# A router stage in steps of sixteen tiles, with its small work done for four tiles at once

## The edit

Stage 4 is written anew. The loop holds 16 tiles, and lags go up to 16 steps. `x1` itself is turned and multiplied by `switch_w`, of which each row's mean is taken off beforehand; the logits are scaled by the row's rstd afterwards, and the bias is added on DVE for four tiles at once. Layernorm factors, choice of expert, ranks and slots are computed for four tiles in one instruction each. All rows of `out` are stored in plain rows by ACT, which also stores `x1`; POOL keeps the scatter of tokens. `bp` goes in as one product with two rows in place of two with one, and the product with `Wp` alternates between two banks. In stage 3 the stash of edge rows is issued by ACT in place of SP, and queries have four buffers in place of two. After stage 4, the token list is read by rows and turned on PE. The second softmax over edges does with one mask array in place of two.

```diff
-def in_step(eng, count, unroll, stages, before_loop=None, chain=None, links=0):
+def in_step(eng, count, unroll, stages, chain=None, links=0, lead=1):
...
-    for n in range(unroll):
-        step(0, n, n)
-    trips = count // unroll - 1
...
+        step(0, n % unroll, n)
+    trips = count // unroll - lead
     with eng.Fori(0, trips) as i:
...
-            step(i + 1, r, None)
...
-            def stash_edges(t, i, j):
-                sp.wait_ge(g2_load[j], i * 32 + 32)
-                sp.sem_inc(sp_settled, 1)
-                sp.dma_start(edge_y_table[bass.ds(t * ROWS, ROWS), :],
-                             g2[:, j, :, :].rearrange("p r d -> p (r d)")).then_inc(g2_stash[j], 16)
...
+            def load_tile(q, r):
+                t = q * RING + r
+                if not isinstance(t, int) or t >= 8:
+                    sp.wait_ge(y_exp, t - 7)
                     sp.sem_inc(sp_settled, 1)
-                    sp.wait_ge(x1_set, t - (G - 2))
+                    sp.wait_ge(b_added, q * (2 * RING) + (2 * r - 14))
                     sp.sem_inc(sp_settled, 1)
-                for d, s_, done in ((q_in, q_table, q4_load), (x_in, x, x4_load), (y_in, y2_table, y4_load)):
+                    sp.wait_ge(o_set, t - 7)
+                    sp.sem_inc(sp_settled, 1)
+                if not isinstance(t, int) or t >= RING:
+                    sp.wait_ge(x1_set, t - (RING - 3))
...
+                for d, s_ in ((y_in[:, r % 8, :], y2_table), (q_in[:, r % 8, :], q_table), (x_in[:, r, :], x)):
                     for a, b in ROW_PARTS:
-                        sp.dma_start(d[a:b, r, :], s_[bass.ds(t * ROWS + a, b - a), :]).then_inc(done[r], 16)
...
-            def store_x1(q, r):
...
-                sp.sem_inc(sp_settled, 1)
-                for a, b in ROW_PARTS:
-                    sp.dma_start(x1_table[bass.ds((q * G + r) * ROWS + a, b - a), :], x1row[a:b, r, :]).then_inc(x1_store[r], 16)
-
-            in_step(sp, MACROS * SUBS, G, [(load_nodes, 0), (store_x1, 4)])
...
+            in_step(sp, MACROS * SUBS, RING, [(load_tile, 0)])
...
+            def add_q(q, r):
+                pool.wait_ge(num_out, q * RING + (r + 2))
+                nc.gpsimd.tensor_tensor(attn[:, r % 4, :], attn[:, r % 4, :], q_in[:, r % 8, :], ALU.add).then_inc(o_set, 1)
...
+            def send_tokens(q, r):
+                b, k = r // QUAD % 2, r % QUAD
+                pool.wait_ge(slot_set, q * (RING // QUAD) + (r // QUAD + 1))
                 settle()
-                nc.gpsimd.tensor_tensor(x_in[:, r, :], x_in[:, r, :], y_in[:, r, :], ALU.add).then_inc(b_added, 1)
-
...
-            def send_tokens(q, r):
-                t, j = q * G + r, r % 2
-                pool.wait_ge(orow_set, t + (G + 1))
-                if not isinstance(t, int) or t:
-
-                    for store in (tok_store, orow_store):
-                        pool.wait_ge(store[1 - j], q * 32 + 16 * ((r + 1) // 2))
-                pool.sem_inc(row_free, 1)
-                pool.indirect_dma_start(token_of_slot, bass.IndirectOffsetOnAxis(slot_i[:, j:j + 1].bitcast(U32), 0),
-                                        token_i[:, j:j + 1], None, bounds_check=P * SL - 1, oob_is_err=False)\
-                    .then_inc(tok_store[j], 16)
-                pool.indirect_dma_start(out, bass.IndirectOffsetOnAxis(row_i[:, j:j + 1].bitcast(U32), 0), orow[:, j, :],
-                                        None, bounds_check=N - 1, oob_is_err=False).then_inc(orow_store[j], 16)
-
-            in_step(pool, NT, G, [(add_biases, 0), (start_rstd, 2), (send_tokens, 4), (add_q, 0)])
...
+            in_step(pool, NT, RING, [(add_q, 3), (start_rstds, 10), (add_biases, 0), (send_tokens, 16)])
...
+            def store_q(t, k):
                 act.wait_ge(snorm_q, t + 1)
-                act.dma_start(q_table[bass.ds(t * ROWS, ROWS), :], qbuf[:, b, :]).then_inc(q_store[b], 16)
+                act.dma_start(q_table[bass.ds(t * ROWS, ROWS), :], qbuf[:, k, :]).then_inc(q_store[k], 16)
+
+            def stash_edges(i, u):
+                t, j = i * SUBS + u // 2, u // 2 % 2
+                act.wait_ge(g2_load[j], i * 64 + (32 * (u // 4) + 32))
+                act.dma_start(edge_y_table[bass.ds(t * ROWS, ROWS), :],
+                              g2[:, j, :, :].rearrange("p r d -> p (r d)")).then_inc(g2_stash[j], 16)
...
                     if n == 0 and not (isinstance(t, int) and t == 0):
-                        store_q(t - 1, 1 - b)
+                        store_q(t - 1, (u - 1) % 4)
+                    if n == 0 and u % 2 == 0 and (not isinstance(i, int) or i < LOGIT_PAIRS):
+                        stash_edges(i, u)
...
-            def normalise(q, r):
-                act.wait_ge(ln4_set, q * G + (r + 1))
-                nc.scalar.activation(xf[:, r, :], x1row[:, r, 0:D], ACT.Identity, bias=x1row[:, r, D + 1:D + 2],
-                                     scale=x1row[:, r, D:D + 1]).then_inc(xf_set, 1)
...
+            def x1_turned(q, r):
+                act.wait_ge(x1t_bank, q * RING + (r + 1))
+                nc.scalar.activation(x1T[:, r % 2, :, :], groups(banks[5][:, 0:MACRO], DC), ACT.Copy).then_inc(x1t_out, 1)
...
+            def store_x1(q, r):
+                if r % QUAD:
+                    return
+                act.wait_ge(meta_set, q * (RING // QUAD) + (r // QUAD + 1))
+                rows = x1_table[bass.ds((q * RING + r) * ROWS, QUAD * ROWS), :].rearrange("(s p) d -> p s d", p=ROWS)
+                for a, b in ROW_PARTS:
+                    act.dma_start(rows[a:b], x1row[a:b, r:r + QUAD, :]).then_inc(x1_store[r // QUAD], 16)
 
             def dropped_row(q, r):
 
-                act.wait_ge(row_set, q * G + (r + 1))
-                nc.scalar.activation(orow[:, r % 2, :], x1row[:, r, 0:D], ACT.Identity, bias=drop_line[:, r % 2, 1:2],
-                                     scale=drop_line[:, r % 2, 0:1]).then_inc(orow_set, 1)
-
-            in_step(act, NT, G, [(q_high, 0), (xf_out, 3), (o_high, 1), (exp_router, 3), (dropped_row, 4), (log_sum, 1), (normalise, 2)],
-                    chain=chain, links=2 * G)
+                b, k = r // QUAD % 2, r % QUAD
+                act.wait_ge(meta_set, q * (RING // QUAD) + (r // QUAD + 1))
+                if k == 0:
+                    act.wait_ge(orow_store[b], q * 64 + 32 * (r // 8 + 1))
+                nc.scalar.activation(orow[:, r % 8, :], x1row[:, r, 0:D], ACT.Identity, bias=drop_line[:, b, k, 1:2],
+                                     scale=drop_line[:, b, k, 0:1]).then_inc(orow_set, 1)
+                if k == QUAD - 1:
+                    act.wait_ge(orow_set, q * RING + (r + 9))
+                    rows = out[bass.ds((q * RING + (r - k)) * ROWS, QUAD * ROWS), :].rearrange("(s p) d -> p s d", p=ROWS)
+                    for lo, hi in ROW_PARTS:
+                        act.dma_start(rows[lo:hi], orow[lo:hi, b * QUAD:(b + 1) * QUAD, :]).then_inc(orow_store[b], 16)
+
+            in_step(act, NT, RING, [(o_high, 4), (q_high, 1), (x1_turned, 7), (sum_exp, 1), (log_sums, 5), (exp_router, 12),
+                                    (dropped_row, 15), (store_x1, 15)])
+            for j in range(RING // QUAD):
+                act.wait_ge(x1_store[j], 32 * (NT // RING + 1))
+            for j in range(2):
+                act.wait_ge(orow_store[j], 32 * (NT // (2 * QUAD) + 1))
             phase_end(act, 4)
...
-                    if n:
-                        dve.wait_ge(q_store[b], i * 64 + (16 * (u // 2) + 16))
-                    elif not isinstance(t, int) or t >= 2:
+                    k = u % 4 if n else b
+                    if n and (not isinstance(t, int) or t >= 4):
+                        dve.wait_ge(q_store[k], i * 32 + (16 * (u // 4)))
...
+            def residual(q, r):
+                t = q * RING + r
+                dve.wait_ge(b_added, q * (2 * RING) + (2 * r + 2))
+                dve.wait_ge(x1_store[r // QUAD], q * 32 + 32)
+                if not isinstance(t, int) or t >= RING:
+                    dve.wait_ge(orow_set, t - 7)
+                dve.wait_ge(mix_bank, t + 1)
+                nc.vector.scalar_tensor_tensor(out=x1row[:, r, 0:D], in0=banks[(4, 7)[r % 2]][0:ROWS, :],
+                                               scalar=y_neg_lse[:, r:r + 1], in1=x_in[:, r, :],
+                                               op0=ALU.add, op1=ALU.add).then_inc(x1_set, 1)
...
+            def x1_variances(q, r):
+                if r % QUAD:
+                    return
+                b = r // QUAD % 2
...
+                    last = nc.vector.bn_aggr(mv4[:, b, k, :], stats4[:, b, k, :])
+                chain.link(last)
+                nc.vector.tensor_scalar(veps4[:, b, :], mv4[:, b, :, 1], EPS, None, ALU.add).then_inc(v4_set, 1)
+
...
+            def take_logits(q, r):
+                if r % QUAD:
+                    return
+                dve.wait_ge(rt_bank, q * RING + (r + QUAD))
```

(162 more changed lines are left out.)

430 lines of the change are left out of this document (186 added, 244 removed).

## The program it belongs to

```
xn  = layernorm(x)
x1  = x + log_softmax(gat(relu(gat(xn)))) + mix(xn)
mix = (q @ context / (q . k_sum) + q) @ Wp.T + bp     # q, k: softmax over 64 channels of each of 8 heads
f   = layernorm(x1)
p   = softmax(f @ switch_w.T + switch_b)              # 16 experts
expert = argmax(p);  pos = rank of the row among the rows of its expert
out = x1 + where(pos < capacity, f @ expert_w[expert].T + expert_b[expert], f) * max(p)
```

## Baseline

| what | value |
|---|---|
| median of three runs | 3658.92 us (3658.15 to 3661.32) |
| the profiled execution: time, span | 3670.73 us, 3669.0 us |
| mean granted TensorE clock in it | 0.911 |
| busy: PE, PEld, DVE, ACT, POOL | 90%, 72%, 56%, 37%, 51% of the span |
| chain that ended last, by engine | PE 56%, issue 13%, POOL 12%, DMA 8%, DVE 7%, ACT 3% |
| the same, two lines of it | stash of edge rows to its table 3%, store of queries 2% |
| POOL scatter of tokens (L1181), 80 times | 1235 ns each |
| stage 4, waits of PE for POOL's addition of q (L2293) | 77.7 us of 850 us |
| stage 4, waits of POOL ahead of the scatter of tokens (L1181) | 117.2 us, 76 times |

### Profiler output for the unedited kernel

How to read it: one execution, slowest core, us unless ns; L and a number is a source line. 1 busy time by engine, 2 the same in 40 slices (tenths; PEclk the granted TensorE clock), 3 DMA queues, 4 the chain that set the end, 5 groups by cost and what they waited for, 6 DMA issues and landing times.

```text
span 3669.0 us, 54227 instructions
## 1 busy us (share of the span) xinstructions
PE 3292.0 (90%) x15610; PEld 2650.0 (72%) x15610; DVE 2055.2 (56%) x5824; ACT 1369.8 (37%) x3309; POOL 1882.8 (51%) x1625
## 2 busy tenths in 40 slices
PE   6999999999989997788899877778889889879998
PEld 4777888888868886677677554667777777757887
DVE  6553343344533333566578554467777777755766
ACT  3333333334311111444455333334444444434443
POOL 2664233333424443566678444456666666644554
PEclk9999999999989998899999988877888887779999
DMA  4445554555331212655554444233333333335553
GB/s 153 127 132 130 176 183 163 182 192 192 123 116 58 80 56 48 190 174 176 177 165 140 148 133 132 63 102 92 92 96 93 100 111 105 107 100 171 166 174 126
DMA packets 209540, 481.07 MB, mean 131 GB/s; under 512 B 74324, under 2 KB 74324, under 8 KB 199202
## 3 DMA queue, kind: packets, MB, share of 16 engines
q1 hardware_dynamic: 123070, 361.62, 31.0%
q0 software_dynamic: 64000, 75.93, 7.6%
q10 hardware_dynamic: 22388, 42.53, 4.2%
HBM read 275.48 MB, written 230.40 MB: 138 GB/s over the span
## 4 chain that ended last, share of the span: by engine, by line
PE 56%; issue 13%; POOL 12%; DMA 8%; DVE 7%; ACT 3%; POOLq 0%; SPq 0%; DVEq 0%; ACTq 0%
PE bank L434 16%; PE bank L436 15%; PE bank L435 15%; DMA edge_y_table<-g 3%; DMA q_table<-qbuf 2%; POOL kbuf L1112 2%; POOL kl L1121 1%; POOL k_total L1116 1%; POOL attn L1171 1%; PE bank L2330 1%; DMA xn<-in_x 1%; POOL h1l L968 1%; PE bank L2364 1%; POOL out L1184 1%; DVE rank L1973 1%
## 5 line engine op out<-in xcount | busy, mean ns | idle before, releaser
L968 POOL TENSOR_TENSOR h1l<-relu,h1h 128x500 fp32r<-128x500 f32 x160 | 267.0, 1676 | 328.4 <-ACT h1h L1273 311.2
L434 PE MATMUL bank<-W2h,h1h 128*125 128x512 f32 x640 | 258.6, 404 | 7.4 <-POOL h1l L968 7.4
L434 PE MATMUL bank<-xTh,W1h 128*128 128x500 f32 x640 | 252.8, 395 | 12.7 <-ACT h1h L1273 11.3
L436 PE MATMUL bank<-W2h,h1l 128*125 128x512 f32 x640 | 254.5, 398 | 0.0
L435 PE MATMUL bank<-W2l,h1h 128*125 128x512 f32 x640 | 253.9, 397 | 0.0
L436 PE MATMUL bank<-xTh,W1l 128*128 128x500 f32 x640 | 252.5, 395 | 0.0
L435 PE MATMUL bank<-xTl,W1h 128*128 128x500 f32 x640 | 249.5, 390 | 0.0
L1377 ACT ACTIVATE kbuf<-kbuf,kq_max 125x64 f32<-125x64 f32 x640 | 161.5, 335 | 230.2 <-DVE kq_max L1780 230.0
L1271 ACT ACTIVATE relu<-bank,b_col 128x500 f32<-128x500 f32 x160 | 108.5, 678 | 271.2 <-PE bank L436 228.9
L1112 POOL TENSOR_TENSOR kbuf<-kbuf,kq_rec 125x512 f32<-125x512 f32 x80 | 131.1, 1639 | 144.3 <-DVE kq_rec L1787 143.8
L1377 ACT ACTIVATE qbuf<-qbuf,kq_max 125x64 f32<-125x64 f32 x640 | 161.3, 334 | 58.8 <-DVE kq_max L1780 54.4
(11 more groups left out here) (377 smaller groups left out, 10177.6 us busy)
## 6 DMA issues: line engine op xcount, KB each, us to landing
xt_hi_table<-xTh SPq DMA_DIRECT2D x20, 1000.0 KB
xt_lo_table<-xTl SPq DMA_DIRECT2D x20, 1000.0 KB
y_table<-y2o ACTq DMA_DIRECT2D x80, 250.0 KB
kTh<-xt_hi_table SPq DMA_DIRECT2D x20, 1000.0 KB, 6.9
kTl<-xt_lo_table SPq DMA_DIRECT2D x20, 1000.0 KB, 13.5
q_table<-qbuf ACTq DMA_DIRECT2D x80, 250.0 KB
x_table<-x1row SPq DMA_DIRECT2D x80, 225.8 KB
xn<-in_x SPq DMA_DIRECT2D x20, 896.0 KB
```

The source lines that it names most:

```text
L434: nc.tensor.matmul(out_, ah, bh, start=first and n == 0, stop=False)
L436: last = nc.tensor.matmul(out_, al, bh, start=False, stop=not more and n == len(terms) - 1)
L968: nc.gpsimd.tensor_tensor(h1l[:, f, :], relu[:, f % 2, :], h1h[:, f, :].bitcast(F32), ALU.subtract).then_inc(h_lo, 1)
```

## Measured

Faster: a run takes 7.1% less time than it did.

The changed kernel takes 3398.6 us (median of four runs, 3388.64 to 3403.2) against 3658.53 us: a ratio of 0.9286, 95% interval 0.9264 to 0.9308, or 260 us less. The two profiled executions stand 282 us apart (spans 3669.0 and 3386.9 us), since that of the kernel before took 3670.73 us, 12 over its median, and that of the changed one was its fastest run. By the traces these 282 us lie as follows; stage 3 is taken to end with DVE's copy of the summed context (at 2378.5 and 2326.2 us).

The account below looks back on a forecast made before the run. The prediction took PE, POOL and DVE as near-equal bounds in stage 4 and PE as the bound in stage 3. Its sum was 3659 - 240 (stage 4) + 15 (set-up and drain) - 35 (stage 3) = 3400 us, range 3300 to 3520.

Parts of the forecast that it names:

- its main term: Stage 4: a tile takes 8.0 us in place of 11.0, 640 us for 80 tiles, a gain of 240.
- set-up and drain: Around stage 4: the 16-step pipeline drains more slowly and the router's set-up does a little more, 15 us back.
- PE stands less and so holds its clock: Stage 4: producers at least a step ahead of consumers let PE hold a clock near 0.95, against 0.81.
- The slow stretches: Stage 4: `Wp` products 0.43 us apart in place of 0.24, after PE has stood, mostly for POOL's addition of q.
- PE's work falls by 0.5 us: Stage 4: PE's work at full clock goes from 8.0 us a tile to about 7.5 without the bias products.
- a stand of 1.5 us before each scatter: Stage 4: POOL, one scatter fewer, is busy 5.5 us a tile, about 7 with this wait.
- one of three engines that bound it: Stage 4: PE, POOL and DVE are so near each other that they mesh imperfectly, so 8.0 us a tile.
- DVE drops to 6 to 6.5 us: Stage 4: DVE's need a tile falls from 7.9 us to an estimated 6 to 6.5.
- four query buffers take the wait for stores away: Stage 3: ends DVE's 70 us wait for query stores and PE's 30 behind it; 35 us counted with the stash.
- the stash issued by ACT frees POOL's gathers: Stage 3: the stash moved to ACT frees POOL's gathers; counted within the same 35 us as the buffers.

## Review

### Why the prediction was right, and which of its steps were not

The forecast was 3400 us, within 3300 to 3520; the kernel took 3398.6. The sum was right, and so was its main term; several steps under it were not. That the sum came within 2 us is luck: by the traces stage 3 gave 52 us in place of 35 and set-up and drain cost 7 in place of 15, and the two profiled executions stand 282 us apart where the medians stand 260.

The main cause is in the router stage: its step no longer makes PE stand and lose its clock, and PE has less to do in it. The stretch of the stage's `Wp` products went from 861 to 625 us, 237 us less. PE's busy time times its granted clock gives its work at full clock: 772 x 0.81 = 625 us before, 593 x 0.92 = 545 after. At the clock of after, the old work would have taken 680 us. So the 237 us split into 92 for the clock (772 - 680), 87 for work that PE lost (680 - 593) and 58 for time in which it has nothing to do (90 - 32). This split is an estimate, worked out with mean clocks.

What the runs show of the reason: the changed kernel was run with a tight order, the addition of q a step closer and behind POOL's other pieces, and attend (DVE's division of the attention output) last in DVE's list. With 2.04 us a tile of added DVE work besides, which makes DVE about as busy as in the kernel before (6.9 us a tile against 7.9), its stretch takes 792 us at a clock of 0.80. That is 167 us more than the changed kernel's, with PE's own work unchanged (671 x 0.80 = 537 us). Of these, 89 are time in which PE has nothing to do and 78 the clock; the change had gained 58 and 92 by the same two.

The order alone gave back far less: the whole kernel was 63 us longer with the addition of q drawn close, and 32 us longer when attend was put last as well. Added work alone, 1.35 us a tile of statistics for DVE in the changed kernel's loose order, cost 45 us, and DVE's busy time in the stretch rose by 62. In the tight order DVE had nothing running for 250 of 658 us, and yet 137 us more of busy time made the stretch 134 us longer: there its list lies in the ring in which PE waits. So less work in DVE's list and lags that take that list out of the ring both count.

Two things stay open. The loose order was tried with two added statistics a tile and the tight one with three, so it is not shown how much of the gain needs both at once. And in the kernel before, the addition of q stood behind two scatters in POOL's list: attend had ended 2.1 us earlier on average, and was waited for in 3 of 79 tiles. So what the scatters, DVE's list and the lags each cost there is not shown.

- *PE stands less and so holds its clock; a tile takes 8.0 us, 640 in all, 240 us gained.* Right: 7.9 us a tile and 237 us. It is in part luck, as the prediction had 7.5 us of PE's work at a clock near 0.95, and the trace has 6.9 at 0.92 and 0.4 us of standing. By the Trainium skill (TensorE: Matmul & The Clock Gate, Part 1) the lower clock is the state of rest, which activity lifts; the runs agree, with 0.92 where PE had nothing running for 32 of 625 us, 0.80 where it had nothing running for 121 of 792, and 0.81 in the kernel before, with 90 of 862.
- *The slow stretches came mostly of POOL's addition of q.* It was the largest wait, 77.7 of 90 us, but to take it away was not enough. In the kernel before, moving the addition and attend ahead in their lists removed it, and the kernel became 1.6% slower: PE then waited 61 us for the one-hot rows at the end of DVE's list. That list had grown, with the same pieces, from 624 to 748 us of busy time, so this run does not tell whether the wait was only the last link of a longer ring.
- *PE's work falls by 0.5 us, to 7.5 us a tile at full clock.* Mis-sized: it falls by 1.0, from 7.9 to 6.9 (625 and 545 us over 79 tiles). The matmuls for the logits' bias and the second one for `bp` are gone, and the counts of rows are made for four tiles at once. Which of PE's pieces make up how much was not tried by itself.
- *POOL, with a stand of 1.5 us before each scatter, needs about 7 us a tile and is one of three engines that bound it.* Wrong for the changed kernel: POOL is busy 5.0 us a tile, its unexplained wait ahead of the scatter fell from 118.6 to 12.3 us, and 1.3 us a tile more of POOL work made the kernel 27 us shorter, not longer. In the kernel before, its two scatters did stand ahead of the addition of q for which PE waited.
- *DVE drops to 6 to 6.5 us.* It is busy 7.1 of 7.9 us, and so near the bound itself, since its small instructions stretch while POOL works; with the addition of q drawn close and attend last in its list, the same work took 5.2.
- *Set-up and drain cost 15 us.* About half: 10 us more before the first `Wp` product and 3 less behind the last.
- *In stage 3 four query buffers take the wait for stores away, the stash issued by ACT frees POOL's gathers, and 35 us come of it.* Stage 3 ended 52 us earlier by the traces, and the prediction leaned on the lesser of the two causes. With two query buffers put back alone the kernel took 13 us longer (3410.6 us); with the stash of edge rows put back on SP alone it took 43 us longer (3443.9 us). In SP's list the stash stood behind the loads of the stage; POOL waited 77.3 us for it in the kernel before, and in the run with it put back PE waited 28.7 us for POOL. The wait for stores was the one that the row of PE showed, not the dearest.

### What to carry to other kernels

In a software pipeline whose engines wait for each other within a step, the engine that PE waits for last can be the end of a ring; find out behind which list each of its pieces stands. Here a tight order cost 32 to 63 us, added DVE work in the loose order 45, and a tight order with added DVE work 171. Judge a stretch in which PE is busy by its granted clock too: 90% busy at 0.81 hid about 1.9 us a tile (92 us of clock and 58 of standing). To learn which engine binds, add work to it in the order in question: here adding to POOL cost nothing in the loose order, while added DVE time showed nearly whole, 54 of 62 us there and 134 of 137 in the tight one. Take the added time from the trace and not from the edit: 108 us of statistics made DVE busy for only 62 us more, and moving two pieces in the kernel before made it busy for 124 us more.

### What had not been expected of the hardware

Small DVE instructions can last as long as POOL has work. A conversion of four elements a partition took 3.44 us in the changed kernel, and ended when POOL paused for 0.18 us; two additions that POOL began after it ran ahead of it. The start and length in us of four instructions of its timeline:

```profile
2601.01 3.44 DVE L2016 CAST token_i<-rowid 125x4 int32<-125x4 f32 x1
2601.86 1.29 POOL L1141 TENSOR_TENSOR attn<-attn,q_in 125x512 f32<-125x512 f32 x1
...
2603.11 1.30 POOL L1153 TENSOR_TENSOR y_in<-y_in,b_bc 125x512 f32<-125x512 f32 x1
...
2604.58 1.28 POOL L1156 TENSOR_TENSOR x_in<-x_in,y_in 125x512 f32<-125x512 f32 x1 [0.18 <-POOL y_in L1153]
```

With attend last in DVE's list, the same instruction fell where POOL had nothing to do:

```profile
2702.71 0.17 DVE L2016 CAST token_i<-rowid 125x4 int32<-125x4 f32 x1
```

Over 2370 to 2990 us of the changed kernel, by form (busy us, mean ns, then the idle time before), a sum of two inputs from SBUF that ran beside POOL's work stretched, and one with an input from a PSUM bank did not:

```profile
L1981 DVE TENSOR_TENSOR logit<-logit,sb_bc 125x64 f32<-125x64 f32 x18 | 16.6, 921 | 0.0
...
L1972 DVE TENSOR_TENSOR rank<-bank,used 125x64 f32<-125x64 f32 x18 | 3.9, 215 | 0.6 <-PE bank L2359 0.6
```

The Trainium skill (SBUF — State Buffer, Who interferes with whom) says that the two engines share a pair of ports that one instruction holds whole, and names these kinds: conversions, and sums of two inputs in SBUF while GpSimd reads. The trace agrees for both. In the kernel before, the same shows at an instruction on 16 elements a partition with two inputs in SBUF (L1973): 2.49 us beside two POOL additions, 0.16 us where POOL had nothing running. That the added POOL work made the kernel shorter goes with this: the same conversion took 588 ns on average there, 1557 ns without, DVE was busy 538 us in place of 559, and the stretch took 605 us in place of 625. That it moved POOL's pauses to a better place was not tried by itself.

A second surprise is a cost inside the change. The two loads of the attention vectors (250 KB each), which SP issued in the kernel before and ACT issues now, beside SP's loads of stage 3, held DVE up for 34 us, and PE stood 27.7 us at the stage's start, where it had stood 13.3 us for its own operands:

```profile
1494.22 0.69 DVE L1798 TENSOR_TENSOR kbuf<-bank,bk_bc 125x512 f32<-125x512 f32 x1 [34.25 <-DMA att_bc<-in_L_gnn_att_dst]
```
